# An eight-core decoder layer: the first inverse deviation on ScalarE and VectorE, and the last chunk's maxima over pairs of units

**Profiler page.** One profiled execution on the slowest core, in us unless ns is written; L12 is line 12 of the kernel. 1 busy time (PEld: TensorE's weight loads), 2 busy tenths in 40 slices (PEclk: granted clock), 3 DMA queues, 4 the chain that ended last, 5 costly groups with the idle time before them and its releaser, 6 DMA issues.

```text
span 163.0 us, 5728 instructions; the slowest of 8 cores (162.4 to 163.0 us)
## 1 busy us (share of the span) xinstructions
PE 151.0 (93%) x2247; PEld 119.6 (73%) x2247; DVE 125.9 (77%) x532; ACT 83.5 (51%) x301; POOL 58.1 (36%) x143
## 2 busy tenths in 40 slices
PE   0599779999999999999999999999999999999982
PEld 0497366986798988878998997769976676656641
DVE  5779858898886699998987999895765367774692
ACT  3666546667866776746345653324262433133741
POOL 5633673144256477561281863020213100000300
PEclk9999999999999999999999999999999999999999
DMA  3999980000000000000000000000000000000000
GB/s 63 254 324 344 328 313 25 0 6 0 4 6 0 4 0 6 0 4 0 6 4 0 4 0 4 32 4 2 4 0 4 6 32 4 0 6 0 32 0 32
DMA packets 3338, 7.57 MB, mean 46 GB/s; under 512 B 496, under 2 KB 1648, under 8 KB 2928
## 3 DMA queue, kind: packets, MB, share of 16 engines
q1 hardware_dynamic: 3312, 7.22, 14.2%
HBM read 6.69 MB, written 0.52 MB: 44 GB/s over the span
## 4 chain that ended last, share of the span: by engine, by line
PE 79%; DVE 8%; ACT 4%; DMA 3%; issue 2%; POOL 1%; SPq 1%; DVEq 0%; ACTq 0%; POOLq 0%
PE ps_rec L1257 23%; PE ps_rec L1278 16%; PE ps_rec L1283 10%; PE ps_a L1336 9%; PE ps_rec L1426 3%; PE ps_x L1296 3%; DMA xin<-in_x 3%; PE ps_gu L1474 3%; PE ps_x L1302 2%; PE ps_f L1302 2%; PE ps_x L1514 1%; DVE amh L1157 1%; PE ps_rec L1397 1%; DVE rec L1039 1%; PE ps_gu L1483 1%
## 5 line engine op out<-in xcount | busy, mean ns | idle before, releaser
L1257 PE MATMUL ps_rec<-warm 128*128 128x376 f16 (+1 forms) x235 | 64.3, 346 | 0.0
L631 ACT ACTIVATE ps_ring<-ps_rec 128x8 f32<-128x8 f32 x127 | 20.6, 163 | 56.6 <-PE ps_rec L1283 55.9
L1278 PEld LDWEIGHTS ps_rec<-gs_hi,a_hi 128*128 128x128 f16 x508 | 31.7, 96 | 17.6 <-DVE gs_hi L858 14.4
L1278 PE MATMUL ps_rec<-gs_hi,a_hi 128*128 128x4 f16 x508 | 42.8, 169 | 0.2
L1278 PE MATMUL ps_rec<-gs_hi,a_lo 128*128 128x4 f16 x508 | 41.3, 167 | 0.0
L858 DVE SCALAR_TENSOR_TENSOR gs_hi<-tau,ps_ring 128x8 f16<-128x8 f32 x127 | 21.2, 167 | 18.8 <-ACT ps_ring L631 16.7
L1278 PEld LDWEIGHTS ps_rec<-gs_hi,a_lo 128*128 128x128 f16 x508 | 32.8, 97 | 0.0
L1283 PE MATMUL ps_rec<-gs_lo,a_hi 128*128 128x4 f16 x508 | 32.7, 169 | 0.0
L862 DVE TENSOR_TENSOR_SCAN gs_lo<-ps_ring,gs_hi 128x24 f16<-128x24 f32 x127 | 26.3, 207 | 4.3
L1257 PEld LDWEIGHTS ps_rec<-warm 128*128 128x128 f16 x235 | 20.2, 97 | 7.5
L1283 PEld LDWEIGHTS ps_rec<-gs_lo,a_hi 128*128 128x128 f16 x508 | 21.3, 97 | 0.0
(11 more groups left out here) (238 smaller groups left out, 280.0 us busy)
## 6 DMA issues: line engine op xcount, KB each, us to landing
w_in<-in_gate SPq DMA_DIRECT2D x1, 1024.0 KB, 10.2
w_in<-in_up SPq DMA_DIRECT2D x1, 1024.0 KB, 12.6
w_in<-in_down SPq DMA_DIRECT2D x1, 1024.0 KB, 15.8
xin<-in_x SPq DMA_DIRECT2D x4, 128.0 KB, 10.2
cin<-in_ctx SPq DMA_DIRECT2D x1, 512.0 KB, 7.0
out<-ot SPq DMA_DIRECT2D x4, 128.0 KB, 1.8
wk<-in_wk SPq DMA_DIRECT2D x1, 256.0 KB, 3.3
wv<-in_wv SPq DMA_DIRECT2D x1, 256.0 KB, 4.6
```

The source lines that it names most:

```text
L631: act.activation(state, halves(ps_rec[s.p], s)[:, :, k * B:(k + 1) * B], ACT.Tanh, scale=1.0 / PRE_SCALE).then_inc(s_state, 1)
L1257: pe.matmul(spare[:, 0:w], warm[:, 0:P], warm[:, 0:w], start=not add, stop=True, skip_group_check=add)
L1278: pe.matmul(out(m), w[:, k2, m * P:(m + 1) * P], gs_hi[q][:, :, k2, 2], start=False, stop=False, skip_group_check=True)
```

**Starting point.**

| | us |
|---|---|
| median of 3 runs | 166.53 |
| lowest, highest | 164.85, 166.54 |
| the profiled execution's own time | 164.78 |
| its span on the slowest core (all cores 162.4 to 163.0) | 163.0 |
| TensorE busy | 151.0 (93%) |
| VectorE busy | 125.9 (77%) |
| ScalarE busy | 83.5 (51%) |
| GpSimd busy | 58.1 (36%) |

**Computes.**

```python
def _layernorm(x, axis=-1, eps=1e-05):
    m = jnp.mean(x, axis=axis, keepdims=True)
    v = jnp.var(x, axis=axis, keepdims=True)
    return (x - m) / jnp.sqrt(v + eps)

# 1: RWKV attention: k, v, r from x mixed with the step before; a stable scan over time with
#    w = -exp(time_decay); out = (sigmoid(r) * wkv) @ W_output.T
# 2: gated recurrence over the 128 time steps, one after the other
def step(carry, xs):
    r, state = carry
    qt, kt, vt = xs
    r = decay * r + kt * vt
    retained = (qt * r).reshape(B, D)
    inp = retained @ Wi.T + bi
    gate = jax.nn.sigmoid(inp @ Wg.T + bg)
    blended = gate * state + (1.0 - gate) * inp
    state = jnp.tanh(blended @ A.T + inp @ Bm.T)
    out = state @ Wo.T + bo
    return ((r, state), out)
# 3: feed-forward, 256 -> 1024 -> 256, ternary weights and 8-bit activations
def _act_quant(x):
    scale = 127.0 / jnp.clip(jnp.max(jnp.abs(x), axis=-1, keepdims=True), 1e-05)
    xq = jnp.clip(jnp.round(x * scale), -128.0, 127.0) / scale
    return x + jax.lax.stop_gradient(xq - x)
gate = jax.nn.silu(_bitlinear(x, w_gate))
up = _bitlinear(x, w_up)
return _bitlinear(gate * up, w_down)
```

**Patch.** Two parts. The first chunk's first inverse deviation was computed by GpSimd as (variance + eps) to the power -0.5; now ScalarE computes the square root with eps as bias and VectorE the reciprocal. For this ScalarE's first instruction is the square root, and the exponential of the decay weights, which was its first, follows. VectorE waits for that exponential two instructions later than before. In the last chunk the maxima of the hidden values are taken over two units (512 columns) at a time, after units 1 and 3, in place of one maximum for each unit; the final maximum reads three columns in place of five.

```diff
@@ -594,7 +594,7 @@
                 pool.tensor_scalar(w_q[:, m, w], w_in[:, m, w], -MAGIC, 1.0, ALU.add, ALU.mult).then_inc(s_wq, 1)
 
             run(None, start=[
-                (rstd, FIRST, 0), (mix_weights_before, 0), (retention_decay,), (rstd, SECOND, 0), (negated_mean, SECOND),
+                (mix_weights_before, 0), (retention_decay,), (rstd, SECOND, 0), (negated_mean, SECOND),
                 (numerator, pool, FIRST), (gate_y, FIRST),
                 (carry, FIRST, oseg, kseg, s_o, carried_o), (carry, FIRST, qseg, bseg, s_q, carried_q),
                 (carry, FIRST, pseg, bvseg, s_p, carried_p), (rstd, FIRST, 1),
@@ -615,9 +615,18 @@
 
         @block.scalar
         def _(act):
-            act.wait_ge(ld_small, 16)
-            act.activation(wdec[:], cols[:, 0, :], ACT.Exp).then_inc(s_exp_w, 1)
             act.wait_ge(s_ident16, 1)
+
+            def deviation_first():
+
+                act.wait_ge(s_norm[0], norm_at(FIRST, "mean"))
+                act.activation(ve[0][FIRST.p][0:FIRST.n], mv[0][FIRST.p][0:FIRST.n, 1:2], ACT.Sqrt,
+                               bias=eps[0:FIRST.n, 0:1]).then_inc(s_norm[0], 1)
+
+            def decay_weight():
+
+                act.wait_ge(ld_small, 16)
+                act.activation(wdec[:], cols[:, 0, :], ACT.Exp).then_inc(s_exp_w, 1)
 
             def step(s, g):
                 k = g - s.first
@@ -814,7 +823,7 @@
                                ACT.Identity, bias=nmagic16[:, 0:1]).then_inc(s_hqT_last[q], 1)
 
             run(step, start=[
-                (evac_first, 0), (evac_first, 1), (scaled_first, 1, 0), (scaled_first, 1, 1), (scaled_first, 2, 0),
+                (deviation_first,), (decay_weight,), (evac_first, 0), (evac_first, 1), (scaled_first, 1, 0), (scaled_first, 1, 1), (scaled_first, 2, 0),
                 (scaled_first, 2, 1), (mix_weights_now, 0), (evac_k, FIRST), (norm1_second,),
                 (exp_key, FIRST), (exp_decay, FIRST), (exp_bonus, FIRST), (evac_v, FIRST), (evac_norm, SECOND),
                 (denominator, FIRST), (evac_r, FIRST), (one_more, FIRST), (square_ctx, FIRST), (evac_k, SECOND),
@@ -892,9 +901,9 @@
 
                 dve.wait_ge(ld_small, 16)
                 dve.wait_ge(s_seg, 1)
-                dve.wait_ge(s_exp_w, 1)
                 dve.tensor_scalar(nfirst[:], cols[:, 1, :], -1.0, None, ALU.mult)
                 dve.tensor_scalar(bgh[:], cols[:, 6, :], 0.5, None, ALU.mult)
+                dve.wait_ge(s_exp_w, 1)
                 dve.tensor_scalar(wdec[:], wdec[:], -1.0, None, ALU.mult).then_inc(s_wdec, 1)
                 dve.wait_ge(s_wdec, 1)
                 for n in dec_seg:
@@ -974,6 +983,11 @@
                 wait(dve, ld_x[s.c], 16)
                 stats(s, 0, xin[0:s.n, s.c, :])
 
+            def inverse_first():
+
+                dve.wait_ge(s_norm[0], norm_at(FIRST, "eps"))
+                dve.reciprocal(rs[0][FIRST.p][0:FIRST.n], ve[0][FIRST.p][0:FIRST.n]).then_inc(s_norm[0], 1)
+
             def unmixed():
 
                 dve.wait_ge(ld_small, 16)
@@ -1159,6 +1173,16 @@
                 if u == UNITS - 1:
                     wait(dve, s_amh, UNITS * (s.c + 1))
                     dve.tensor_reduce(amax[0:s.n], amh[0:s.n], AX.X, ALU.max).then_inc(s_amax, 1)
+
+            def last_pair_max(j):
+
+                wait(dve, s_h, UNITS * LAST.c + 2 * j + 2)
+                dve.tensor_reduce(amh[0:LAST.n, UNITS - 2 + j:UNITS - 1 + j], hid[0:LAST.n, 2 * j * UW:2 * (j + 1) * UW],
+                                  AX.X, ALU.max,
+                                  apply_absolute_value=True).then_inc(s_amh, 1)
+                if j == 1:
+                    wait(dve, s_amh, UNITS * LAST.c + 2)
+                    dve.tensor_reduce(amax[0:LAST.n], amh[0:LAST.n, UNITS - 2:], AX.X, ALU.max).then_inc(s_amax, 1)
 
             def hidden_scales(s):
                 n = s.n
@@ -1206,7 +1230,7 @@
                                   -MAGIC16, None, ALU.add).then_inc(s_hqT_last[q], 1)
 
             run(step, start=[
-                (stats1, FIRST), (unmixed,), (norm1, dve, FIRST), (constants,), (mixed_first, 0), (mixed_first, 1),
+                (stats1, FIRST), (unmixed,), (inverse_first,), (norm1, dve, FIRST), (constants,), (mixed_first, 0), (mixed_first, 1),
                 (stats1, SECOND), (mixed_first, 2), (scan_max, FIRST), (difference, dve, FIRST, 1),
                 (decay_difference, FIRST), (difference, dve, FIRST, 2), (scan_q, FIRST), (bonus_q, FIRST),
                 (weighted, dve, FIRST), (scan_p, FIRST), (bonus_p, FIRST), (reciprocal, FIRST, 0),
@@ -1239,9 +1263,8 @@
                 + weight_pieces(weight_sum, SUM_AT_VECTOR, SUM_VECTOR) + weight_pieces(clip_weights, CLIP_AT), end=[
                 (stats3, LAST), (centre3, dve, LAST), (absmax3, LAST), (invert_max, LAST),
                 (scale_x, LAST), (quantise_x, LAST), (clamped_max, LAST), (residual3, CHUNKS[-2]), (copy_state, LAST), (hidden_last, LAST, 0),
-                (hidden_last, LAST, 1), (hidden_max, LAST, 0),
-                (hidden_last, LAST, 2), (hidden_max, LAST, 1), (hidden_last, LAST, 3), (hidden_max, LAST, 2),
-                (hidden_max, LAST, 3), (hidden_scales, LAST), (quantise_quarter, 1), (quantise_quarter, 2),
+                (hidden_last, LAST, 1), (last_pair_max, 0),
+                (hidden_last, LAST, 2), (hidden_last, LAST, 3), (last_pair_max, 1), (hidden_scales, LAST), (quantise_quarter, 1), (quantise_quarter, 2),
                 (quantise_quarter, 3), (hidden_clamped, LAST), (evac_quarter, 0), (evac_quarter, 3),
                 (residual3, LAST)])
```

**Predicted.** The prediction took a serial recurrence of 128 steps, untouched by the change, to set the kernel's end. It summed 166.53 + 0 (prologue) + 0.1 (tail) to 166.6, then took 166.3 us as likeliest given earlier runs' spread, range 164.7 to 167.2.

**Effect.** Run time went up by 0.77%.

The changed kernel is slower. Its median was 166.32 us (166.08 to 166.57, 20 runs) against 164.97 us (164.7 to 166.54, 20 runs) for the kernel before: ratio 1.0077, 95% interval 1.0065 to 1.0090. The medians lie 1.35 us apart. Every ratio here is taken over fast runs alone and need not be the quotient of the two medians; one execution of a later kernel, 176.64 us with one die at a granted clock of 0.83 to 0.87, is left out of its ratio. The 166.53 that stood ahead of the prediction was the median of three runs and lay at the top of what twenty runs gave.

What follows compares the result with a forecast made beforehand.

Steps and rivals of the forecast that it cites:

- the inverse deviation 0.45 us sooner: Prologue: ScalarE's square root and VectorE's reciprocal ready near 3.9 us, some 0.45 sooner than GpSimd's power at 4.32.
- The square root was taken at 0.2 us: Prologue, ScalarE: the square root estimated at 0.2 us, as its other one-column operations.
- a second load that gives the gain back: Prologue: the exponential's own 1.28 us load moves wdec from 4.83 to about 5.2; mixed_first stays near 6.12 (was 6.14).
- The prologue's path: Up to step 0 the chain runs through the second chunk's load, landing at 7.79; prologue 0, with -0.2 to +0.2 us.
- The tail would lose 0.1 us: Last chunk's tail: the pair maximum waits for a whole product; 1.07 us before, 1.13 to 1.2 after, 0.1 slower.
- Another 1.28 us load: Evacuations after the Sqrt load tables again: two 1.28 us loads less 0.7 slack, about 168.4; slower by over 1% 0.06.
- The forecast 166.3 us: Whole kernel: likeliest time 166.3 us, range 164.7 to 167.2; within 1% given chance 0.77.

**Why the prediction was wrong.**

The main cause of the 1.35 us is one table load of 1.28 us on ScalarE that moved from 0.72 us, where it ran in idle time, to behind the wait for the first chunk's first mean, where the first normalisation waits for it. With only ScalarE's other wait, for the identity, put behind the square root, so that the load carried no wait, the changed kernel went from 166.65 to 165.99 us on one chip, with the kernel before at 165.61, and the stretch from the mean to step 0 of the recurrence from 23.18 to 22.25 us.

1. The square root and the reciprocal would bring the inverse deviation 0.45 us sooner. This is the step that failed. It put the square root right behind the mean, because the first table load had stood at 0.72 us in the kernel before and was taken to stay there. It stayed there only while it carried no wait. In the changed kernel, with waits for the identity and for the mean ahead of the first activation, the load carried the wait for the mean, ran from 4.18 to 5.46 us on the slowest core, and the normalisation started 1.91 us after the mean in place of 0.95: 0.96 later, where 0.45 sooner was forecast. With the load out of the way it started 0.56 after the mean, 0.39 sooner than before, so the cost of the handoff was judged nearly right, and the place of its table load was not. The square root was taken at 0.2 us and measured 0.29. The Trainium skill, "ScalarE: Activation LUTs", section "What ACT_TABLE_LOAD costs", states about 280 ns plus 0.83 ns an element for an activation with a per-partition bias; the trace agrees, with 0.29 us for this one.

2. The exponential would need a second load that gives the gain back through the decay weights and VectorE's constants. The mechanism was right. With an exponential in place of the square root, so that one table served both, the first mixing (VectorE's first work behind the constants) started 3.63 us after the mean in place of 3.91 when the first load waited, and 2.28 in place of 2.50 when it didn't. It costs 0.22 to 0.28 us there, and it was the lesser part. The Trainium skill, "ScalarE: Activation LUTs", section "Table sets: the hidden batching unit", counts two loads for an exponential and a square root; the trace agrees, with loads at 4.18 and 5.79 us and only one when the square root was replaced by an exponential.

3. The prologue's path would run through the second chunk's load, so that nothing done to the first normalisation could reach the end, and the prologue was put at 0, with 0.2 to either side. This step failed too: it measured 1.17 us. The path was read from the slowest core alone. In the kernel before the chain passed the first chunk's load and GpSimd's power on the seven other cores, and on all eight the stretch from the first mean to step 0 was 21.95 to 22.41 us; after the change 23.06 to 23.27, with both table loads on the chain of every core. Even on the slowest core the other path had little slack: from its 22.41 against 21.95 to 21.98 on the rest, the first normalisation could slip by only about 0.45 us (an estimate) before it bound there, and it slipped by 0.96. In a later set of runs the same prologue, with the pair maxima behind it, took the second chunk's or the key weights' load on seven of eight cores, with 22.28 us at the median; the path of one core didn't settle it.

4. The tail would lose 0.1 us, since a maximum over two units must wait for a whole product. That held: from the copy of the last chunk's quantised input (the xqT eviction) to the final maximum it took 4.54 us before and 4.68 after, one wide maximum 0.69 us, forecast 0.68 to 0.74. With the pair maxima alone the kernel took 165.7 against 165.37 us, with an interval too wide to show so little by time.

5. Another 1.28 us load was named as the strongest way to a slower kernel, by evacuations that load a table again behind the square root. None of them did: up to step 0 the changed kernel has the two loads and no third. The load that cost time was the first one, which had been taken to be free.

6. The forecast 166.3 us and the 166.32 measured agree by accident. It stood for no change from a median of three runs at 166.53; twenty runs of the kernel before gave 164.97. What was forecast was a ratio of about 1, and it was 1.0077.

The sum by the traces: 23.14 - 21.97 = 1.17 us in the prologue and 4.68 - 4.54 = 0.14 in the tail make 1.31, of 1.35 measured.

What stays open: how much of the prologue's gain could be kept. With both table loads and the first one ahead, the kernel took 165.99 against 165.61 us for the kernel before, ratio 1.0020 with an interval on both sides of 1; 0.14 us of that is the tail's, and the rest isn't accounted for. With one load ahead of the mean (the root left out) the first mixing was 0.45 us sooner than in the kernel before, but that kernel took 165.93 against 165.37 us, again with an interval on both sides of 1, and on six of its cores the chain ran through the key weights' or the second chunk's load instead.

**What to carry to other kernels.**

Before an activation with a new function is made the first of an engine's program, look at which wait its table load carries: two waits ahead of it here put one on the load, and 1.28 us of idle-time work became 1.28 us of path. Moving a wait that the activation doesn't need behind it, one line, took the load off the path and 0.66 us off the kernel, though it made it no faster than it had been before the change. Read the chain on all cores, and how much slack the other paths have, before calling a stage off the path; here the slowest core showed another chain than the seven beside it, and its slack was smaller than the delay.

**What the runs showed of the hardware.**

Table loads stood close to their neighbours: the square root began 0.01 us after the load ended (5.46, 5.47), and the second load 0.03 us after the square root ended (5.76, 5.79). The Trainium skill, "ScalarE: Activation LUTs", section "What ACT_TABLE_LOAD costs", states about 1.283 us for the load and about 1.38 us of drain on every switch to another set. The load agrees, at 1.28 us in every row here; the drain doesn't show in these rows: from the square root's end (5.76) to the exponential's start (7.08) the switch took 1.32 us in all.

In the two runs with the first table load ahead of the mean, VectorE's operation on the decay weights took 0.17 us on thirteen cores, and 0.35 to 0.41 on the three on which GpSimd was scaling the key weights at that moment; the two on the decay constants behind it took 0.82 in place of 0.48.

The time from an issue to its landing differed between runs and cores enough to hide tenths of a microsecond: the key weights' load of 256 KB took 3.2 to 4.4 us on the cores of the kernel before and 3.4 to 6.3 us on those of the first run with the load ahead.
